# Layer norm and attention products: reciprocals kept in PSUM, full products on VectorE, low halves on GpSimd

## What was changed

`rstd` and `rz` lose their SBUF tiles: Ln and Exp of ScalarE write back to the PSUM bank that holds their input. The product `hf` moves from GpSimd to VectorE (for segment 3 of the norms ahead of attention it is written over `rstd` in PSUM). `hlo` moves to GpSimd except for that segment 3. The squares of segments 2 and 3 ahead of W1 move from VectorE to GpSimd, as does the scaling of `rsum`. `kbc` becomes a tensor by tensor product with a broadcast operand. The PSUM banks for the variances change, and with them three waits of TensorE. The weight folds of layers 2 and 3 move to a later place in VectorE's list.

```diff
-        EMBED, VAR = (0, 4, 6, 5), ((1, 2, 6, 6), (7, 4, 6, 7))
+        EMBED, VAR = (0, 4, 6, 5), ((1, 2, 4, 6), (7, 4, 6, 7))
...
+        def rstd(j, s):
+
+            return bank(VAR[j % 2][s])[:, 0:SEG]
+
+        def on_psum(j, s):
+
+            return j % 2 == 0 and s == SEGS - 1
...
-            dve.tensor_tensor(feats(hhi)[:, seg(s)], feats(xc)[:, seg(s)], feats(rstd)[:, seg(s)], ALU.mult).then_inc(hi_done, 1)
+            dve.tensor_tensor(feats(hhi)[:, seg(s)], feats(xc)[:, seg(s)], feats(rstd(j, s)), ALU.mult).then_inc(hi_done, 1)
+
+        def dve_full(j, s):
+
+            dve = nc.vector
+            dve.wait_ge(rstd_done, SEGS * j + s + 1)
+            if on_psum(j, s):
+                dve.tensor_tensor(feats(rstd(j, s)), feats(xc)[:, seg(s)], feats(rstd(j, s)), ALU.mult).then_inc(hf_done[s], 1)
+            else:
+                after(dve, lo_done[s], j)
+                dve.tensor_tensor(feats(hf)[:, seg(s)], feats(xc)[:, seg(s)], feats(rstd(j, s)), ALU.mult).then_inc(hf_done[s], 1)
+
+        def lo(engine, j, s):
+
+            engine.wait_ge(hi_done, SEGS * j + s + 1)
+            engine.wait_ge(hf_done[s], j + 1)
+            product = feats(rstd(j, s)) if on_psum(j, s) else feats(hf)[:, seg(s)]
+            engine.tensor_tensor(feats(hlo)[:, seg(s)], product, feats(hhi)[:, seg(s)], ALU.subtract).then_inc(lo_done[s], 1)
...
-            dve.tensor_scalar(kbc[:, :], mask, bank(KVSUM)[:, D:D + 1], None, ALU.mult).then_inc(kbc_done, 1)
+            dve.tensor_tensor(kbc[:, :], mask, bank(KVSUM)[:, D:D + 1].broadcast_to([P, P]), ALU.mult).then_inc(kbc_done, 1)
...
-            dve.tensor_tensor(qz[:, seg(s)], qp[:, seg(s)], rz[:, seg(s)], ALU.mult).then_inc(qz_done, 1)
+            dve.tensor_tensor(qz[:, seg(s)], qp[:, seg(s)], bank(DEN[s])[:, 0:SEG], ALU.mult).then_inc(qz_done, 1)
...
-            act.activation(rstd[:, seg(s)], rstd[:, seg(s)], ACT.Exp, scale=-0.5).then_inc(rstd_done, 1)
+            act.activation(rstd(j, s), rstd(j, s), ACT.Exp, scale=-0.5).then_inc(rstd_done, 1)
...
+        def pool_square(j, s):
+            pool = nc.gpsimd
+            pool.wait_ge(x_ready[s], j + 1)
+            after(pool, var_done, SEGS * (j - 1) + s + 1)
+            pool.tensor_tensor(sq[:, seg(s)], xc[:, seg(s)], xc[:, seg(s)], ALU.mult).then_inc(sq_done[s], 1)
...
-            if s == SEGS - 1:
-                pe.wait_ge(ln_done, SEGS * j + (1 if j % 2 else 3))
-            pe.matmul(bank(VAR[j % 2][s])[:, 0:SEG], ones[:, :], sq[:, seg(s)], start=True, stop=True).then_inc(var_done, 1)
+            if j % 2 and s == SEGS - 1:
+                pe.wait_ge(hf_done[0], j + 1)
+            pe.matmul(rstd(j, s), ones[:, :], sq[:, seg(s)], start=True, stop=True).then_inc(var_done, 1)
...
-            pe.wait_ge(hi_done, SEGS * (2 * l + 1) + (s + 1 if t == 0 else SEGS))
+            if t == 0:
+                pe.wait_ge(hi_done, SEGS * (2 * l + 1) + s + 1)
+            else:
+                pe.wait_ge(hf_done[SEGS - 1], 2 * l + 2)
...
-                    full(pool, 2 * l, 0)
-                    full(pool, 2 * l, 1)
+                    lo(pool, 2 * l, 0)
                     lo(pool, 2 * l, 1)
-                    full(pool, 2 * l, 2)
                     lo(pool, 2 * l, 2)
...
-                    full(pool, 2 * l + 1, 0)
-                    full(pool, 2 * l + 1, 1)
+                    pool_square(2 * l + 1, 2)
+                    pool_square(2 * l + 1, 3)
                     lo(pool, 2 * l + 1, 0)
-                    full(pool, 2 * l + 1, 2)
-                    full(pool, 2 * l + 1, 3)
+                    lo(pool, 2 * l + 1, 1)
                     lo(pool, 2 * l + 1, 2)
                     lo(pool, 2 * l + 1, 3)
...
                     dve_hi(2 * l, 3)
+                    dve_full(2 * l, 3)
+                    lo(dve, 2 * l, 3)
                     dve_kp(l, 0)
-                    full(dve, 2 * l, 3)
                     dve_kp(l, 1)
-                    lo(dve, 2 * l, 3)
...
-                    dve_square(2 * l + 1, 2)
                     dve_add_attn(l, 3)
-                    dve_hi(2 * l + 1, 0)
-                    dve_square(2 * l + 1, 3)
-                    dve_hi(2 * l + 1, 1)
-                    dve_hi(2 * l + 1, 2)
-                    lo(dve, 2 * l + 1, 1)
-                    dve_hi(2 * l + 1, 3)
+                    for s in range(SEGS):
+                        dve_hi(2 * l + 1, s)
+                        dve_full(2 * l + 1, s)
+                    if l == 0:
+                        folds(dve, 2)
+                        dve_plus(2)
+                    if l == 1:
+                        folds(dve, 3)
+                        dve_plus(3)
...
+                    pe_kvsum(l, 0)
                     pe_kv_lo(l, 3)
-                    pe_kvsum(l, 0)
```

More of the change, by code:

```diff
@@ L91, in encoder_ffn @@
         half_neg, eps = sb("half_neg", [P, CH]), sb("eps", [P, CH])
-        sq, rstd, hf = sb("sq", [P, T]), sb("rstd", [P, T]), sb("hf", [P, T])
+        sq, hf = sb("sq", [P, T]), sb("hf", [P, T])
         hhi, hlo = sb("hhi", [P, T], F32R), sb("hlo", [P, T], F32R)
@@ L110, in encoder_ffn @@
         qp, kp, v = sb("qp", [P, T], F32, lay), sb("kp", [P, CH, D], F32, lay), sb("v", [P, CH, D + 2], F32, lay)
-        rz, qz = sb("rz", [P, T], F32, lay), sb("qz", [P, T], F32, lay)
-        emb, xn0 = rz, qp
+        emb, qz = sb("emb", [P, T], F32, lay), sb("qz", [P, T], F32, lay)
+        xn0 = qp
         kbc, kvm, kvt = sb("kbc", [P, P], F32, lay), sb("kvm", [P, P], F32, lay), sb("kvt", [P, P], F32, lay)
@@ L196, in fold_bank @@
         def fold_bank(l, n):
-            return ((3, 4) if l == 0 else (1, 5))[n]
+            return ((3, 5) if l == 0 else (1, 5))[n]
         def f_slots(l):
             return range(4 * l, min(4 * l + 4, FSLOTS))
+        def rstd(j, s):
+            return bank(VAR[j % 2][s])[:, 0:SEG]
+        def on_psum(j, s):
+            return j % 2 == 0 and s == SEGS - 1
         def keys(s):
@@ L289, in dve_row_sums @@
             dve.tensor_reduce(rsum[:, :], wall[:, l % 2, OW2:WCOLS].rearrange("p (k d) -> p k d", d=D), AXIS.X, ALU.add).then_inc(sums_done, 1)
-            dve.wait_ge(sums_done, 2 * l + 1)
-            dve.tensor_scalar(rsum[:, :], rsum[:, :], 1.0 / D, None, ALU.mult).then_inc(sums_done, 1)
         def after_products(engine, j, s):
@@ L303, in dve_hi @@
             if j == 0 and s == 0:
-                dve.wait_ge(set_done, 4)
+                dve.wait_ge(set_done, 2)
             dve.wait_ge(rstd_done, SEGS * j + s + 1)
             after_products(dve, j, s)
-            dve.tensor_tensor(feats(hhi)[:, seg(s)], feats(xc)[:, seg(s)], feats(rstd)[:, seg(s)], ALU.mult).then_inc(hi_done, 1)
+            dve.tensor_tensor(feats(hhi)[:, seg(s)], feats(xc)[:, seg(s)], feats(rstd(j, s)), ALU.mult).then_inc(hi_done, 1)
[12 more added lines that the diff above has]
+            engine.tensor_tensor(feats(hlo)[:, seg(s)], product, feats(hhi)[:, seg(s)], ALU.subtract).then_inc(lo_done[s], 1)
         def dve_kp(l, s):
@@ L421, in act_last_state @@
             act.activation(sq[:, seg(s)], y, ACT.Square, bias=cent[:, L + l:L + l + 1]).then_inc(sq_done[s], 1)
[L423 to L427, removed]
         def act_ln_var(j, s):
             act = nc.scalar
[L432 to L437, removed]
+            act.wait_ge(var_done, SEGS * j + s + 1)
+            act.activation(rstd(j, s), rstd(j, s), ACT.Ln, bias=EPS_LN, scale=1.0 / D).then_inc(ln_done, 1)
         def act_rstd(j, s):
@@ L465, in act_ln_den @@
             act.wait_ge(den_mm, SEGS * l + s + 1)
-            act.activation(rz[:, seg(s)], bank(DEN[s])[:, 0:SEG], ACT.Ln, bias=EPS_ATTN).then_inc(lnden_done, 1)
+            den = bank(DEN[s])[:, 0:SEG]
+            act.activation(den, den, ACT.Ln, bias=EPS_ATTN).then_inc(lnden_done, 1)
         def act_rz(l, s):
@@ L470, in act_rz @@
             act.wait_ge(lnden_done, SEGS * l + s + 1)
-            act.activation(rz[:, seg(s)], rz[:, seg(s)], ACT.Exp, scale=-1.0).then_inc(rz_done, 1)
+            den = bank(DEN[s])[:, 0:SEG]
+            act.activation(den, den, ACT.Exp, scale=-1.0).then_inc(rz_done, 1)
         def act_relu(l, t):
@@ L484, in act_f_hi @@
                 act.activation(fhi[:, k * NT:(k + 1) * NT], fw[:, k * NT:(k + 1) * NT], ACT.Copy).then_inc(fhi_done, 1)
[L487 to L499, removed]
+        def pool_square(j, s):
[3 more added lines that the diff above has]
+            pool.tensor_tensor(sq[:, seg(s)], xc[:, seg(s)], xc[:, seg(s)], ALU.mult).then_inc(sq_done[s], 1)
         def pool_centre(l):
             pool = nc.gpsimd
+            pool.wait_ge(sums_done, 2 * l + 1)
+            pool.tensor_scalar(rsum[:, :], rsum[:, :], 1.0 / D, None, ALU.mult).then_inc(sums_done, 1)
             pool.wait_ge(sums_done, 2 * l + 2)
@@ L559, in pe_fold @@
             pe.wait_ge(fold_in, 2 * l + n + 1)
+            if l == 0 and n == 1:
+                pe.wait_ge(x_ready[SEGS - 1], 1)
             if l > 0:
@@ L586, in pe_kv_hi @@
```

(24 more changed lines are left out.)

## The computation

```python
def _linear_attention(q, k, v):
    qp = jax.nn.elu(q) + 1.0
    kp = jax.nn.elu(k) + 1.0
    kv = jnp.einsum('bshd,bshm->bhmd', kp, v)
    ksum = jnp.sum(kp, axis=1)
    z = 1.0 / (jnp.einsum('blhd,bhd->blh', qp, ksum) + EPS_ATTN)
    return jnp.einsum('blhd,bhmd,blh->blhm', qp, kv, z)

def _encoder_layer(x, Wq, bq, Wk, bk, Wv, bv, Wo, bo, W1, b1, W2, b2, ln1_s, ln1_b, ln2_s, ln2_b):
    h = _layernorm(x, ln1_s, ln1_b)
    ...
    attn = _linear_attention(q, k, v).reshape(b, t, d)
    x = x + (attn @ Wo + bo)
    h = _layernorm(x, ln2_s, ln2_b)
    h = jax.nn.relu(h @ W1 + b1) @ W2 + b2
    return x + h
```

## Baseline

| what | value |
|---|---|
| time, median of 3 runs | 207.83 us (207.03 to 208.42) |
| profiled execution, slowest core | 207.7 us |
| TensorE busy | 178.5 us (86%) |
| VectorE busy | 159.9 us (77%) |
| ScalarE busy | 129.1 us (62%) |
| GpSimd busy | 89.8 us (43%) |
| mean granted TensorE clock by core | 0.958 to 0.982 |
| chain that ended last | TensorE 48%, VectorE 26%, issue 9%, ScalarE 9%, DMA 5% |
| GpSimd `hf` (line 492), 28 times | 25.5 us, 926 ns each |
| VectorE `hhi` (line 307), 32 times | 21.5 us, 682 ns each |
| VectorE `qz` (line 345), 16 times | 7.7 us, 486 ns each |

### One profiled run, no edit

The page is one execution under the profiler, slowest core; times in us unless marked ns, Lnnn a source line. Parts: engine busy times, 40 slices in busy tenths (PEclk is TensorE's granted clock), DMA queues, the critical chain, the costliest instruction groups (busy, mean ns, idle before and its releaser), DMA issues.

```text
span 207.7 us, 3094 instructions; the slowest of 8 cores (204.1 to 207.7 us)
## 1 busy us (share of the span) xinstructions
PE 178.5 (86%) x954; PEld 146.9 (71%) x954; DVE 159.9 (77%) x366; ACT 129.1 (62%) x308; POOL 89.8 (43%) x105
## 2 busy tenths in 40 slices
PE   8369689899788999978899959899939998999971
PEld 8149587789666789857689756689937766888850
DVE  1556969997989998889998988997956847555264
ACT  2234636687666778766677747574717258999661
POOL 8343820859825768934858931920033402000020
PEclk9856969999999999999999999999996999999999
DMA  5999204000003100000000000000000000000002
GB/s 113 256 314 326 111 3 118 35 1 3 2 0 108 43 5 0 0 2 0 3 0 0 3 0 0 2 0 5 0 6 0 3 0 0 0 3 2 0 24 77
DMA packets 2618, 8.13 MB, mean 39 GB/s; under 512 B 420, under 2 KB 932, under 8 KB 2472
## 3 DMA queue, kind: packets, MB, share of 16 engines
q1 hardware_dynamic: 2312, 7.62, 11.8%
q10 hardware_dynamic: 288, 0.28, 0.8%
HBM read 7.38 MB, written 0.52 MB: 38 GB/s over the span
## 4 chain that ended last, share of the span: by engine, by line
PE 48%; DVE 26%; issue 9%; ACT 9%; DMA 5%; POOL 1%; DVEq 0%; SPq 0%; ACTq 0%; POOLq 0%
PE bank L849 8%; PE bank L852 7%; DMA wall<-wpack 5%; PE bank L687 4%; PE bank L633 4%; DVE hlo L499 4%; PE bank L576 3%; DVE hhi L307 3%; PE bank L608 3%; PE bank L610 3%; PE bank L609 3%; PE bank L564 3%; ACT rstd L442 3%; PE bank L659 2%; PE bank L602 2%
## 5 line engine op out<-in xcount | busy, mean ns | idle before, releaser
L492 POOL TENSOR_TENSOR hf<-xc,rstd 127x256 f32<-127x256 f32 x28 | 25.5, 926 | 24.5 <-ACT rstd L442 24.5
L307 DVE TENSOR_TENSOR hhi<-xc,rstd 127x256 fp32r<-127x256 f32 x32 | 21.5, 682 | 2.8 <-ACT rstd L442 2.8
L510 POOL TENSOR_TENSOR wlo<-wall,whi 128x512 fp32r<-128x512 f32 (+1 forms) x11 | 13.3, 1208 | 23.9 <-ACT whi L393 23.9
L477 ACT ACTIVATE ahi<-bank 128x512 fp32r<-128x512 f32 x32 | 16.5, 605 | 7.6 <-PE bank L687 7.6
L576 PE MATMUL bank<-sq,ones 128*128 128x256 f32 x64 | 19.4, 405 | 1.5 <-DVE fold L268 1.4
L437 ACT ACTIVATE rstd<-bank 128x256 f32<-128x256 f32 x32 | 12.2, 381 | 13.1 <-PE bank L576 12.3
L356 DVE SCALAR_TENSOR_TENSOR alo<-bank,ahi 128x512 fp32r<-128x512 f32 x32 | 19.5, 675 | 0.2 <-ACT ahi L477 0.2
L849 PE MATMUL bank<-ahi,fhi 128*128 128x512 f32 x40 | 16.0, 401 | 1.5 <-DVE g L888 0.8
L499 POOL TENSOR_TENSOR hlo<-hf,hhi 127x256 fp32r<-127x256 f32 x20 | 16.0, 808 | 1.8 <-DVE hhi L307 0.8
L678 PE MATMUL bank<-hhi,whi 128*128 128x256 f32 x64 | 16.2, 290 | 0.4 <-DVE hhi L307 0.2
L408 ACT ACTIVATE sq<-xc 128x256 f32<-128x256 f32 x27 | 11.1, 418 | 8.0 <-DVE xc L362 3.7
(11 more groups left out here) (156 smaller groups left out, 514.4 us busy)
## 6 DMA issues: line engine op xcount, KB each, us to landing
fw<-fpack SPq DMA_DIRECT2D x1, 2816.0 KB, 18.9
wall<-wpack SPq DMA_DIRECT2D x4, 448.0 KB, 7.0
wall<-wpack SPq DMA_DIRECT2D x4, 320.0 KB, 7.4
xt<-x SPq DMA_DIRECT2D x2, 256.0 KB, 5.1
rz<-embed SPq DMA_DIRECT2D x1, 512.0 KB, 8.5
out<-ob SPq DMA_DIRECT2D x4, 128.0 KB, 1.9
cst<-consts ACTq DMA_DIRECT2D x1, 256.0 KB, 6.7
br<-brow SPq DMA_DIRECT2D x4, 3.5 KB
```

The costliest lines, as they stand in the source:

```text
L307: dve.tensor_tensor(feats(hhi)[:, seg(s)], feats(xc)[:, seg(s)], feats(rstd)[:, seg(s)], ALU.mult).then_inc(hi_done, 1)
L492: engine.tensor_tensor(feats(hf)[:, seg(s)], feats(xc)[:, seg(s)], feats(rstd)[:, seg(s)], ALU.mult).then_inc(hf_done[s], 1)
```

## A guess before measuring

TensorE, busy 86% of the span with unchanged matmuls, could lose only idle time. Gains of 2.75 us a layer, 11 us over four, less about 2 us, gave 199.0 us, range 194.5 to 203.5 us.

## Timing with the edit

Change in run time: -4.6%.

| | before | after |
|---|---|---|
| time, median | 208.11 us (4 runs) | 198.62 us (4 runs, 197.69 to 199.18) |
| ratio, 95% interval | | 0.9543 (0.9506 to 0.9579) |
| profiled span, slowest core | 207.7 us | 195.9 us |
| median span of the eight cores | 205.55 us | 195.15 us |

The kernel became 4.6% faster, 9.5 us by the medians. First the page of the profile after: its head, busy times, shares of the chain that ended last, and the groups of GpSimd's low halves and VectorE's rounded products. Ahead of the bar a group has its count, behind it busy us and mean ns, then idle time before it.

The account below looks back on a forecast made before the run.

Parts of the forecast that it names:

- Keys and values: End of each layer's keys and values: full product and low half at once after the rounding, 1.1 us saved a layer.
- Key-sum mask and denominators: Each layer: mask from 1.20 to about 0.28 us removes a 0.65 us wait; first product with the denominators saves 0.3 us.
- Ahead of W1: Each layer before W1: low halves reach TensorE in time, removing 0.63 us and part of a wait before; 0.7 us net.
- The charge that I had set against this gain for GpSimd's slower squares: Ahead of W1: a slower square on GpSimd, set against the gain there, with 0.7 us left; no separate size given.
- Waits that surface: All layers: about 2 us taken off for folds ahead of the ReLU low halves in two layers and other surfacing waits.
- The way to slower that I named: GpSimd's squares hold the variance matmul and VectorE's alternating products arrive late, each a microsecond a norm: about 211 us.

## Afterwards

### Why the prediction was right in its sum, and which steps missed

I had forecast 199.0 us (194.5 to 203.5); it took 198.62 us. The main cause of the gain is that VectorE's products that normalise the state (a rounded and a full one for each 256 tokens) and those with the denominators no longer have both operands in SBUF, so GpSimd's work beside them no longer holds them up. With the reciprocals put back in SBUF and every other part of the change kept, the kernel took 210.3 us, 0.9977 of the kernel before (0.9942 to 1.0011): the whole gain was gone. The products show it one by one. Over the eight cores of the kernel before, 168 of the 288 rounded and full products on VectorE took over 0.45 us, up to 1.49 us; each of them began while a GpSimd operation ran and ended 0.28 us behind its end. Those that began with GpSimd idle took 0.41 to 0.43 us, and after the change all took 0.41 to 0.42 us. When GpSimd's low halves were cut from 256 columns to 2, the four layers took 7.0 us less with SBUF reciprocals and 1.1 us less with PSUM reciprocals.

The Trainium skill, page "SBUF — State Buffer", section "SBUF: two separate sides", states the mechanism: VectorE and GpSimd share one port pair under an exclusive lock, which a VectorE operation with two SBUF inputs needs against a GpSimd operation that reads SBUF, and the loser waits for the whole instruction. The trace agrees: with SBUF reciprocals a product of 0.41 us that began 0.08 us behind a GpSimd operation of 1.26 us took 1.46 us, and so ended 0.28 us behind it.

The rest of the change, taken together, gains nothing without the PSUM operands. The run with SBUF reciprocals kept the new lists of instructions, the cheaper mask and the moved folds (the scaling of a later layer's weights), and it came out level with the kernel before; with PSUM reciprocals the mask was worth 2.4 us and the moved folds cost 3.3 us. What the new sharing out of the products is worth by itself was not separated, nor were the two reciprocals tried one at a time. The Trainium skill, page "PSUM — Partial Sum Buffer", section "The four PSUM rules", says that GpSimd cannot touch PSUM; no run here shows it. By it the full products have to leave GpSimd once `rstd` lives in PSUM, so PSUM with the old sharing was not tried.

Step by step, by the differences of start times from the first key matmul of a layer on:

- Keys and values, forecast 1.1 us a layer: right in three layers, 1.12 to 1.16 us. In the second layer 2.03 us, of which 0.45 us is a fold that left this place: it came back with the folds put back.
- Key-sum mask and denominators, forecast 0.65 + 0.3 us: 0.95 to 1.14 us. The mask alone was sized too small where it was held up: with the old operation put back this stage grew by 0.8 us in three of four layers, 2.4 us in all. In the first layer of that run the old operation was hardly held up (0.33 us against 1.1 us); in the kernel before it took 1.20 us there on six of eight cores, so what the first layer gained by the mask stays open.
- Ahead of W1, forecast 0.7 us a layer: 0.99 to 1.11 us from the first high to the first low matmul. The charge that I had set against this gain for GpSimd's slower squares was not there: with the squares back on VectorE this stage moved by 0.06 us at most.
- Waits that surface, forecast 2 us off for all: 3.8 us. This is the step that failed most, in size and in place. I had the moved folds ahead of the ReLU low halves; in fact they hold the addition that empties a PSUM bank, and TensorE's last block of W1 waits 1.6 us for that bank in each of two layers. Held up by GpSimd, one fold and the bias row took 0.79 and 1.03 us, against 0.28 and 0.34 us alone: the change freed the products from this and moved other operations into it. With the folds at their old places the two stages lost 3.75 us, and 0.45 us came back elsewhere.
- Ahead of the first key matmul 0.7 us was gained that I had not named (17.02 to 16.35 us). The kernels with the mask, the folds or the squares put back, or with short low halves in PSUM, do the same there and took 16.48 to 16.95 us on other chips, so part of it may be chance.

So the gross gain was undersized (11 us against 13.7 us in the layers) and the deduction too (2 against 3.8 us). The two errors nearly cancel, and that 199.0 us came so close to 198.62 us is luck in that part. The way to slower that I named, squares holding the variance matmul by a microsecond a norm, was not seen.

### What to carry to other kernels

Look for one VectorE operation whose durations fall in two levels, and lay the long ones beside GpSimd's timeline: if each long one begins while a GpSimd operation runs and ends a fixed time behind it, give the operation a PSUM operand before moving work between the engines. Here that turned a rearrangement that gained nothing without it into 4.6%. When operations are moved in a list, look not only at what follows them but at which buffer the next instruction frees, and for whom: with the weight folds left at their old places the four layers took 108.5 us instead of 111.8 us.

### What the runs showed of the hardware that I had not expected

- A tensor by scalar operation with one tensor in SBUF is held up beside GpSimd too: the old mask operation, put back, took 0.33 us in the first layer and 1.1 us in the others, a fold 0.28 and 0.79 us, the bias row 0.34 and 1.03 us. As a tensor by tensor product with a broadcast PSUM operand the mask took 0.29 us in all four layers. A reduction over one SBUF tensor was not held up (0.67 to 0.68 us with and without GpSimd).
- The hold-up goes both ways. In the kernel before, GpSimd's low halves that began under a rounded product with two SBUF operands took 0.91 to 0.93 us, and 0.73 to 0.75 us under the same product with a PSUM operand after. With SBUF reciprocals and short low halves, a rounded product and the centring of the weights began within 8 ns of each other in the second layer. On six of eight cores the product took 0.43 us and the centring 1.54 to 1.55 us instead of 1.26 us; on the other two the product took 1.53 us.
